# Head projections on separate row halves of TensorE, whole heads copied by ScalarE

### What is the reference?

```python
cq = _rms(x @ Wcq, q_norm_w)
qn = (cq @ Wq_nope).reshape(B, T, N_HEAD, NOPE).transpose(0, 2, 1, 3)
qr = _rope((cq @ Wq_rope).reshape(B, T, N_HEAD, ROPE).transpose(0, 2, 1, 3), cos, sin)
q = jnp.concatenate([qn, qr], -1)
ckv = _rms(x @ Wckv, kv_norm_w)
kn = (ckv @ Wk_nope).reshape(B, T, N_HEAD, NOPE).transpose(0, 2, 1, 3)
v1 = (ckv @ Wv).reshape(B, T, N_HEAD, VDIM).transpose(0, 2, 1, 3)
kr = _rope((x @ Wk_rope / N_HEAD).reshape(B, T, 1, ROPE).transpose(0, 2, 1, 3), cos, sin)
k1 = jnp.concatenate([kn, jnp.broadcast_to(kr, (B, N_HEAD, T, ROPE))], -1)
o1 = _attn(q, k1, v1, causal[None, None])
sel = jnp.take_along_axis(x, idx[..., None], 1)          # 128 tokens by score
ks = (sel @ Wsel_k).reshape(B, KEEP, N_HEAD, HD).transpose(0, 2, 1, 3)
vs = (sel @ Wsel_v).reshape(B, KEEP, N_HEAD, VDIM).transpose(0, 2, 1, 3)
ks = jnp.concatenate([ks[..., :NOPE], _rope(ks[..., NOPE:], cos, sin)], -1)
o2 = _attn(q, ks, vs)
kw = (x @ Wwin_k).reshape(B, T, N_HEAD, HD).transpose(0, 2, 1, 3)
vw = (x @ Wwin_v).reshape(B, T, N_HEAD, VDIM).transpose(0, 2, 1, 3)
kw = jnp.concatenate([kw[..., :NOPE], _rope(kw[..., NOPE:], cos, sin)], -1)
o3 = _attn(q, kw, vw, winmask[None, None])
o = g[:, 0] * o1 + g[:, 1] * o2 + g[:, 2] * o3
```

### What does the change do?

The sources `cnH`, `xnH`, `selH` are written to both row halves, the weights lie in both halves too, and each token tile (or half of the heads, for the selected tokens) is one product on its own row half with a bank of its own. ScalarE copies all 48 columns of a head; VectorE multiplies from the copy in `toks`. The order of the projections is q, w, s, k1. Some front and back stages sit in other half rounds, and the fourth layer norm writes straight to its kept tile.

```diff
-        PROJECTED = [(kind, half_) for half_ in range(2) for kind in ("q", "w", "k1", "s")]
+        PROJECTED = [(kind, half_) for half_ in range(2) for kind in ("q", "w", "s", "k1")]
...
-            PE=(1, 2, 3, 4, 7, 9, 13, 15, 18, 19, 21, 23, 26, 27, 28, 30),
-            DVE=(0, 1, 2, 4, 7, 9, 13, 15, 16, 18, 19, 20, 23, 24, 26, 27, 28, 29, 30),
-            ACT=(4, 23, 27, 30),
-            POOL=(1, 15, 19, 22),
+            PE=(1, 2, 3, 4, 7, 11, 13, 16, 18, 19, 21, 23, 25, 26, 28, 30),
+            DVE=(0, 1, 2, 4, 7, 11, 13, 16, 17, 18, 19, 20, 23, 24, 25, 27, 28, 29, 30),
+            ACT=(4, 21, 27, 30),
+            POOL=(1, 16, 19, 22),
...
-            PE=(9, 10, 11, 12, 14, 20, 21, 27, 28, 29, 31),
+            PE=(9, 10, 11, 12, 14, 20, 21, 27, 28, 29, 30),
...
-            ACT=(10, 11, 12, 20, 21, 31),
-            POOL=(9, 14, 17, 20, 29),
+            ACT=(10, 11, 12, 20, 21, 30),
+            POOL=(9, 14, 17, 20, 28),
...
+                    for low in range(2):
+                        to = out[C * low:C * low + C, half_, :].rearrange("p (h d) -> p h d", d=HD)
+                        sp.dma_start(to[:, :, 0:NOPE], heads_in[:, of, 0:NOPE]).then_inc(S("head_weights"), 16)
+                        sp.dma_start(to[:, :, NOPE:HD], heads_in[:, of, 64:64 + ROPE]).then_inc(S("head_weights"), 16)
...
-            pe.wait_ge(S("head_weights"), 16 * 12)
+            pe.wait_ge(S("head_weights"), 16 * 24)
+            pe.wait_ge(S("value_weights"), 16 * 4)
...
                 if kind == "H":
-                    pe.wait_ge(S("nope_kept"), n * len(PROJECTED) + k + 1)
-                    if PROJECTED[k] in ROTATED:
-                        pe.wait_ge(S("rope_parts"), n * len(ROTATED) + ROTATED.index(PROJECTED[k]) + 1)
+                    pe.wait_ge(S("heads_kept"), n * len(PROJECTED) + k + 1)
...
+                for t in range(NT):
+                    if unit == "vs":
+                        rows = slice(C * t, C * t + C)
+                        m = pe.matmul(heads[:, t, 0:T], selH[rows, :], w_vs[rows, :], start=True, stop=True)
+                        continue
+                    rows = slice(C * t + 32, C * t + C) if unit == "v1" else slice(C * t, C * t + C)
+                    src, w = (cnH, w_v1) if unit == "v1" else (xnH, w_v)
+                    m = pe.matmul(heads[:, t, :], src[rows, t * P:(t + 1) * P], w[rows, :], start=True, stop=True)
...
+                for t in range(NT):
+                    rows, cols = slice(C * t, C * t + C), slice(t * P, (t + 1) * P)
+                    if kind == "s":
+                        m = pe.matmul(heads[:, t, 0:HALF * HD // 2], selH[rows, :], w_s[rows, half_, :], start=True, stop=True)
+                    elif kind == "k1":
+                        rows = slice(C * t + 32, C * t + C)
+                        m = pe.matmul(heads[:, t, 0:T], cnH[rows, cols], w_kn[rows, half_ * T:(half_ + 1) * T],
                                       start=True, stop=True)
-                        continue
-                    pe.matmul(heads[:, 0, t * T:(t + 1) * T], tokens, w[:, half_, 0:T], start=True, stop=True)
-                    m = pe.matmul(heads[:, 1, t * P:(t + 1) * P], tokens, w[:, half_, T:T + P],
-                                  start=True, stop=True)
+                    else:
+                        src, w = (cnH, w_cn) if kind == "q" else (xnH, w_k)
+                        m = pe.matmul(heads[:, t, 0:HALF * HD], src[rows, cols], w[rows, half_, :], start=True, stop=True)
...
-                tokens = 1 if kind == "s" else NT
-                act.activation(toks[:, SLOT[kind]:SLOT[kind] + tokens, half_ * HALF:(half_ + 1) * HALF, 0:NOPE],
-                               heads[:, 0, 0:tokens * T].rearrange("p (t h d) -> p t h d", t=tokens, d=NOPE),
-                               ACT.Copy).then_inc(S("nope_kept"), 1)
...
+                    out = toks[:, at:at + NT, of, 0:HD]
+                    in_ = heads[:, :, 0:HALF * HD].rearrange("p t (h d) -> p t h d", d=HD)
+                act.activation(out, in_, ACT.Copy).then_inc(S("heads_kept"), 1)
...
-                            act.activation(dst[rows, :], src[rows, :], ACT.Copy).then_inc(S("handed"), 1)
+                            act.activation(dst[0:C, :], src[rows, :], ACT.Copy)
+                            act.activation(dst[C:P, :], src[rows, :], ACT.Copy).then_inc(S("handed"), 1)
...
-                V.tensor_copy(all_t4[:, image, :, :], t4[:, :, :])
-                yield
-                dve.wait_ge(S("xn4"), n)
-                link(V.tensor_copy(all_x4[:, image, :, :], x4[:, :, :]))
-                dve.sem_inc(S("x4_kept"), 1)
...
-                    dve.wait_ge(S("projected"), n * len(PROJECTED) + k + 1)
+                    dve.wait_ge(S("heads_kept"), n * len(PROJECTED) + k + 1)
...
-                    src = heads[:, 1, 0:tokens * P]
...
+                    src = toks[:, at:at + tokens, half_ * HALF:(half_ + 1) * HALF, NOPE:HD]
+                    turn_by = lambda table: table[:, 0:tokens, :].unsqueeze(2).broadcast_to((P, tokens, HALF, ROPE))
+                    V.tensor_tensor(ta[:, i % 2, 0:tokens, :, :], src, turn_by(ropec), ALU.mult)
+                    V.tensor_tensor(tb[:, i % 2, 0:tokens, :, :], src, turn_by(ropes), ALU.mult)\
                         .then_inc(S("rope_parts"), 1)
```

More of the change, by code:

```diff
@@ L127, in build @@
         w_k = sb("w_k", [P, 2, HALF * HD])
+        w_s = sb("w_s", [P, 2, HALF * HD // 2])
+        w_vs = sb("w_vs", [P, HEADS * VDIM // 2])
         w_kn = sb("w_kn", [P, HEADS * NOPE])
         qtab = kq[:, :, :].rearrange("p k n -> p (k n)")[:, mn:mn + T]
-        ropec = sb("ropec", [P, NT, 8])
-        ropes = sb("ropes", [P, NT, 2, HALF, 8])
+        ropec = sb("ropec", [P, NT, ROPE])
+        ropes = sb("ropes", [P, NT, ROPE])
         wc_kv = sb("wc_kv", [P, 13, P])
@@ L175, in build @@
         kb = sb("kb", [P, NT, 2, 8])
-        ta = sb("ta", [P, 2, NT, 2, HALF, 8])
-        tb = sb("tb", [P, 2, NT, 2, HALF, 8])
+        ta = sb("ta", [P, 2, NT, HALF, ROPE])
+        tb = sb("tb", [P, 2, NT, HALF, ROPE])
         cnH = sb("cnH", [P, T])
@@ L218, in build @@
         m3 = sb("m3", [P, C])
-        t4 = sb("t4", [P, NT, C])
-        x4 = sb("x4", [P, NT, C])
         all_t4 = sb("all_t4", [P, B, NT, C])
@@ L286, in build @@
         PROJECT_AT = {8 * half_ + 4 + i: (kind, half_) for half_ in range(2) for i, kind in
-                      enumerate(("q", "w", "k1", "s"))}
+                      enumerate(("q", "w", "s", "k1"))}
         TURN_AT = [2 * k + 8 for k in range(PAIRS)]
@@ L427, in _ @@
             sp.dma_start(masks32, masks_in).then_inc(S("masks"), 16)
-            for out, rows, name in ((w_cn, P, "w_q"), (w_k, P, "w_k")):
+            for out, name in ((w_cn, "w_q"), (w_k, "w_k")):
                 a = lo[name][0]
-                heads_in = late_in[0:rows, a:a + HEADS * 128].rearrange("p (h m) -> p h m", m=128)
+                heads_in = late_in[0:C, a:a + HEADS * 128].rearrange("p (h m) -> p h m", m=128)
                 for half_ in range(2):
                     of = slice(half_ * HALF, half_ * HALF + HALF)
[L433 to L438, removed]
+                    for low in range(2):
+                        to = out[C * low:C * low + C, half_, :].rearrange("p (h d) -> p h d", d=HD)
+                        sp.dma_start(to[:, :, 0:NOPE], heads_in[:, of, 0:NOPE]).then_inc(S("head_weights"), 16)
+                        sp.dma_start(to[:, :, NOPE:HD], heads_in[:, of, 64:64 + ROPE]).then_inc(S("head_weights"), 16)
@@ new lines, in _ @@
+            a = lo["w_k"][0]
+            sel_in = late_in[C:P, a:a + HEADS * 128].rearrange("p (h m) -> p h m", m=128)
+            for half_ in range(2):
+                for low in range(2):
+                    first = half_ * HALF + low * HALF // 2
+                    of = slice(first, first + HALF // 2)
+                    to = w_s[C * low:C * low + C, half_, :].rearrange("p (h d) -> p h d", d=HD)
+                    sp.dma_start(to[:, :, 0:NOPE], sel_in[:, of, 0:NOPE]).then_inc(S("head_weights"), 16)
+                    sp.dma_start(to[:, :, NOPE:HD], sel_in[:, of, 64:64 + ROPE]).then_inc(S("head_weights"), 16)
@@ new lines, in _ @@
+            sp.wait_ge(S("late"), 16)
+            a, v = lo["w_v1"][0], lo["w_v"][0]
+            sp.dma_start(late[96:P, a:a + HEADS * VDIM], late_in[32:C, a:a + HEADS * VDIM]).then_inc(S("value_weights"), 16)
+            sp.dma_start(late[C:P, v:v + HEADS * VDIM], late_in[0:C, v:v + HEADS * VDIM]).then_inc(S("value_weights"), 16)
+            for x in range(2):
+                sp.dma_start(w_vs[C * x:C * x + C, :], late_in[C:P, v + T * x:v + T * x + T])\
+                    .then_inc(S("value_weights"), 16)
@@ L560, in filled @@
                             toks[:, at:at + tokens, half_ * HALF:half_ * HALF + HALF, NOPE + 8 * d:NOPE + 8 * d + 8],
-                            ta[:, i % 2, 0:tokens, d, :, :], tb[:, i % 2, 0:tokens, 1 - d, :, :], ALU.add)
```

(57 more changed lines are left out.)

### Where does the old version spend its time?

One profiled execution on the slowest core, in us unless ns is written; L12 is line 12 of the kernel. 1 busy time (PEld: TensorE's weight loads), 2 busy tenths in 40 slices (PEclk: granted clock), 3 DMA queues, 4 the chain that ended last, 5 costly groups with the idle time before them and its releaser, 6 DMA issues.

```text
span 1031.8 us, 22157 instructions
## 1 busy us (share of the span) xinstructions
PE 895.3 (87%) x9150; PEld 613.3 (59%) x9150; DVE 598.2 (58%) x1687; ACT 436.4 (42%) x734; POOL 205.0 (20%) x274
## 2 busy tenths in 40 slices
PE   5878789899989899989988999899899989877877
PEld 4766565566656666666656666566565655644553
DVE  6353545663597358745875477637773655462456
ACT  0002235443454245425543464445445535524654
POOL 1011100120123012311241124102411231140122
PEclk9999899999999999999999999999999989997988
DMA  7000000000000000000100000100000000021000
GB/s 190 2 6 1 1 7 21 22 22 26 22 22 23 26 22 22 23 27 6 30 30 26 1 22 27 37 2 22 22 26 23 26 32 23 21 69 30 2 1 22
DMA packets 27140, 25.31 MB, mean 25 GB/s; under 512 B 16480, under 2 KB 22240, under 8 KB 26912
## 3 DMA queue, kind: packets, MB, share of 16 engines
q1 hardware_dynamic: 27040, 23.90, 8.1%
HBM read 19.16 MB, written 4.72 MB: 23 GB/s over the span
## 4 chain that ended last, share of the span: by engine, by line
PE 63%; DVE 18%; ACT 9%; issue 5%; DMA 2%; POOL 2%; SPq 0%; DVEq 0%; POOLq 0%; ACTq 0%
PE ring L904 9%; PE side_a L624 5%; PE pv L943 5%; PE pv L925 4%; ACT pr L1160 4%; PE ring L859 4%; PE heads L847 3%; DVE rden L1639 3%; PE side_a L631 2%; PE heads L884 2%; PE ring L899 2%; PE ring L867 2%; DVE img L1357 2%; PE heads L844 2%; PE side_a L668 2%
## 5 line engine op out<-in xcount | busy, mean ns | idle before, releaser
L1160 ACT ACTIVATE pr<-ring 128x1024 f32<-128x1024 f32 (+1 forms) x128 | 120.9, 944 | 118.5 <-PE ring L908 64.9
L904 PE MATMUL ring<-kq 64*128 64x256 f32 (+2 forms) x1280 | 137.7, 342 | 0.8 <-ACT kq L1205 0.5
L904 PEld LDWEIGHTS ring<-kq 64*128 64x128 f32 x1280 | 93.0, 188 | 44.9 <-issue 35.8
L1197 ACT ACTIVATE kq<-ring 128x896 f32<-128x896 f32 x64 | 58.8, 919 | 92.7 <-PE ring L859 92.7
L1624 DVE TENSOR_REDUCE toks<-heads 128x2 f32<-128x512 f32 x64 | 44.2, 691 | 86.4 <-PE heads L889 85.2
L1649 DVE SCALAR_TENSOR_TENSOR ob<-pv,all_gates,scale 128x256 f32<-128x256 f32 x96 | 46.3, 482 | 77.5 <-issue 33.3
L1639 DVE RECIPROCAL rden<-pv 128x256 f32<-128x256 f32 x32 | 56.1, 1753 | 40.6 <-PE pv L925 40.6
L1629 DVE TENSOR_REDUCE toks<-heads 128x4 f32<-128x512 f32 x64 | 44.2, 690 | 53.4 <-PE heads L884 53.0
L1205 ACT ACTIVATE kq<-ring 128x256 f32<-128x256 f32 x64 | 24.4, 382 | 115.8 <-PE ring L867 115.8
L559 POOL TENSOR_TENSOR toks<-ta,tb 128x128 f32<-128x128 f32 (+1 forms) x96 | 40.3, 439 | 160.2 <-DVE tb L1614 160.2
L859 PE MATMUL ring<-early,toks 128*128 128x128 f32 x448 | 62.2, 279 | 11.2 <-ACT pr L1160 10.5
(11 more groups left out here) (379 smaller groups left out, 1763.5 us busy)
## 6 DMA issues: line engine op xcount, KB each, us to landing
scale<-branch_scale SPq DMA_DIRECT2D x128, 96.0 KB, 2.3
branch_scale<-rden SPq DMA_DIRECT2D x32, 128.0 KB, 1.7
late<-in_late SPq DMA_DIRECT2D x1, 2158.5 KB, 8.3
xin<-in_x SPq DMA_DIRECT2D x16, 64.0 KB, 2.2
pr<-in_prep SPq DMA_DIRECT2D x1, 602.0 KB, 3.8
y<-ob SPq DMA_DIRECT2D x8, 64.0 KB, 1.9
kq<-in_masks SPq DMA_DIRECT2D x1, 480.0 KB, 8.4
toks<-in_final SPq DMA_DIRECT2D x1, 434.0 KB, 4.8
```

Of the source, the lines that this page charges most:

```text
L904: m = pe.matmul(ring[:, j, at:at + nq], kq[rows, k, key0:key0 + P], kq[rows, k, Q + q_:Q + q_ + nq], start=r % 2 == 0, stop=at > P)
L1160: act.activation(out, in_, ACT.Exp, scale=SCALE).then_inc(S("exp_done"), 1)
L1197: act.activation(kq[:, k, :], flat[:, 0:WIDE], ACT.Copy).then_inc(S("turned"), 1)
```

### How fast was the old version?

| | |
|---|---|
| median of 3 runs | 1038.12 us (1030.46 to 1038.23) |
| the profiled execution, its span | 1033.71 us, 1031.8 us |
| mean granted TensorE clock | 0.97 of full speed |
| busy: TensorE, its weight loads | 895.3 us (87%), 613.3 us (59%) |
| busy: VectorE, ScalarE, GpSimd | 598.2 us (58%), 436.4 us (42%), 205.0 us (20%) |
| chain that ended last | TensorE 63%, VectorE 18%, ScalarE 9%, issue 5% |

### Faster or slower?

Run time went down by 2.9%.

| | before | after |
|---|---|---|
| median | 1034.29 us (4 runs, 1029.95 to 1038.23) | 1004.64 us (4 runs, 999.47 to 1007.62) |
| ratio | | 0.9709, 95% interval 0.9642 to 0.9776 |
| span of the profiled execution | 1031.8 us | 997.7 us |
| its mean granted clock | 0.970 | 0.947 |
| TensorE busy | 895.3 us | 862.1 us |

The account below looks back on a forecast made before the run. TensorE was taken to bound the stretch where images overlap. From 1038 us, 41 us (about 75 per cent of 54 us saved) came off and 1 us for weight transfers was added: 998 us, 8 times in 10 between 980 and 1018 us.

Parts of the forecast that it names:

- TensorE bounds the stretch where images overlap, and two products on separate row halves run side by side: Overlapping images: TensorE busy 98.71 of 107 us; paired projections save 6.8 us an image, 54 us over eight.
- their terms in the sum: Projections, per image: q and w save 2.6 us with some overhead, k1 1.0, v1 and vw 2.0.
- A quarter of the saving is lost to waits that come out: Waits hidden behind TensorE come out, so about 75 per cent of the saving is counted: 41 us.
- ScalarE's copies cost about 0.2 us more and have room: ScalarE copies 768 columns instead of 512, perhaps 0.2 us more, sources handed over twice; busy 47 of 107 us.
- The extra weight transfers cost 1 us: At the start, 28 small weight transfers replace 12; most of the extra hides, 1 us added.
- The way to a slower kernel: VectorE's queue held in six rotated fills, maxima 1.5 us late each: 24 us more, 1062 us; over 1 per cent slower 0.04.

### Why was the prediction right, and where it was not?

The prediction was 998 us (980 to 1018) for a kernel that measured 1004.64 us; it counted 54 us of TensorE time saved, 75 per cent of it kept, and 1 us lost at the start. Direction and range were right. Inside, the granted clock was left out and the moved stages were given next to no price; the two in part made up for each other, so that the number came within 7 us is in part luck.

*TensorE bounds the stretch where images overlap, and two products on separate row halves run side by side.* Right, and the main cause of the 30 us gained. A q projection fell from 1.50 to 0.75 us, a 512-column value projection from 2.0 to 1.1 us, and TensorE's busy time in a steady image at full clock from 97.91 to 91.36 us: 6.55 us saved where 6.8 were predicted. With both token tiles put on one row half for five of the seven kinds of product (all but the two on the selected tokens) and all else of the change kept, the kernel took 1051.1 us, slower than before by 1.7 per cent, in part at a lower clock (a median of 0.924). In an image at full clock these five pairs are worth 4.0 us of the 7.24 gained, and 4.8 us of busy time where their terms in the sum came to 5.6; the rest of the change is worth 3.2 us, with 1.8 us of busy time where 1.2 were counted. The Trainium skill says that a product with few rows takes as long alone as a full one and that the gain lies in concurrent tiles (TensorE: Matmul & The Clock Gate, Why this matters for your kernels); the trace agrees, with 1.12 us for k1 on 32 rows of one half and 1.13 us on 128.

*A quarter of the saving is lost to waits that come out.* The waits did come out, and something else paid for them: the moves, that is the stages of the other chains put into other rounds and s ahead of k1, to which the prediction gave no weight beyond the order. With the new projections but the rounds and order of the kernel before, TensorE's idle time rose from 8.9 to 11.0 us an image, a third of the 6.55 us saved; it stood 1.6 us before the selected tokens (0.9 us before, 0.3 us in the change). With the moves alone, on the old projections, idle time fell to 6.5 us. With both it is 9.2 us, and 8.0 us in the image at full clock, where it was 8.7 before: so that image kept all of its saving, 106.63 to 99.39 us.

In time the two halves do not simply add up. The new projections in the old rounds took 1027.3 us and the moves alone 0.9973 of the kernel before (0.9945 to 1.0001), but both together 1004.6 us. As idle time adds up and the clock does not (every steady image at 0.95 with the old rounds and at 0.98 with the moves alone, 0.95 to 1.00 with both), in the steady images the excess lies with the clock; why it is higher with both stays open.

*The clock was left out.* This is the step that failed. The profile before had shown it: 0.74 from 100 to 125 us, in the images where little overlaps. After the change it is 0.66 from 85 to 150 us, where it was 0.89, and the way from the first projection of image 0 to that of image 1 took 82.8 instead of 76.3 us. Ahead of TensorE's second projection the wait grew from 0.35 to 1.87 us, and the clock fell to half right behind it. Two parts of the change lengthen that wait. The copy of whole heads (0.81 us instead of 0.60) and the source written twice (0.42 and 0.41 us instead of once) stand in one queue ahead of it: with the new projections but the old rounds it was 0.81 us. And the moved stages take two other products of TensorE out of it: with the moves alone it was 1.22 us. So the moves, which gain in the steady images, lose in image 0, from 76.3 to 79.4 us by themselves.

With the source written first the wait was 0.91 us and the product behind it still ran at full speed; with matmuls added in image 0 whose results nobody reads the fall came at 106 instead of 93 us. With five of the seven kinds of product back at their old length the clock was as low (0.60), so shorter products are not by themselves the cause. That it is the waits is argued from what stands before the falls, and not shown apart from the rest. The Trainium skill describes the clock gate as set by how busy the engine has been of late (TensorE: Matmul & The Clock Gate, Part 1: The HAM clock gate); the trace agrees in image 0, where the clock fell behind waits of 1.87 and 2.24 us. Which later wait holds the clock down to 144 us was not settled, and neither mend moved the total by more than its uncertainty (0.9665 of before with the added matmuls and 0.9689 with the source first, beside 0.9709).

How much the clock took in all can only be estimated. Thirteen runs of the kernel before had a mean clock of 0.955 to 0.970, and the ends of that range 1041.9 and 1030.4 us, 0.77 us for each 0.001; thirteen others, measured later, had 1039.6 us at 0.957 and 1029.0 us at 0.975, 0.59 us for each 0.001. Four runs of the changed kernel were at 0.938 to 0.947, 1007.6 and 999.5 us, 0.91 us for each 0.001. The medians, 0.963 and 0.9415, lie 0.0215 apart: 13 to 20 us. By stretch it is less: image 0 lost 6.4 us, and the four steady images have 4 us more of busy time at a lower clock than before, together some 10 us. Added to the 30 us measured, these estimates make 40 to 50 us, between the 40 us that the prediction counted on and its 54 us of TensorE work.

*ScalarE's copies cost about 0.2 us more and have room.* The size was right (811 against 598 ns); that they have room held in the steady images; in image 0 the longer copy and the second write of the source made TensorE's wait about 0.5 us longer (0.35 to 0.81 us with the old rounds).

*The extra weight transfers cost 1 us.* Mis-sized: TensorE waited for the last of them to 30.60 us and the first projection came 2.9 us later. It hardly matters: with the wait moved to the first projection, which then came 1.4 us earlier, the kernel took 1005.5 us.

*The way to a slower kernel, copy, rotation and addition in series holding up the maxima,* did not show: a steady image has 9.2 us of idle time where it had 8.9.

### What carries over to other kernels?

Products that fill half the rows or fewer cost half when two of them stand on separate row halves and in separate banks, and where TensorE is the bound that time comes back, if the stages that follow are moved with it; try the new order on the new work too, and read idle time and clock apart, as on the old work the moves took 2.4 us of idle time out of each image and the total did not show it. Price every wait that grows on TensorE where little else overlaps, since one 1.9 us wait there was followed by a clock at half speed. Read the granted clock by stretch before and after, and the mean clock beside each run's time.

### What was not expected of the hardware?

One kernel's time moves by over a per cent with its mean clock: the kernel before took 1030.4 us at 0.970 and 1041.9 us at 0.955. And the clock does not simply follow the idle time: the change with the old rounds ran every steady image at 0.95 with 11.0 us idle in each, where the change itself ran the same stretch at 0.95 to 1.00 with 9.2 us; but with the moves alone the clock was 0.98 in each with only 6.5 us idle, where the kernel before, with 8.9 us, had 0.98 and 1.00 by turns. What in these images brings it down stays open.
